# The weight numbers of the first layer, the order of its early transfers, and a new order of steps on every engine

## The chip, the cores and the metric

The kernel runs on all 8 cores of one Trainium2 chip. Each core works on an eighth of the batch and no core sends anything to another. The metric is the device time of the slowest core, in microseconds (us).

## What is computed

Six graph layers on `x` (64 graphs, 128 nodes, 384 features) with an adjacency matrix `adj` per graph. Each of four blocks reads a normalised, rectified copy of `x` and adds its result to `x`:

```
h = relu(layernorm(x));  x = x + digcn(h, adj)        # 2 layers, numbered 0 and 1
h = relu(layernorm(x));  x = x + attention(h, adj)    # 12 heads, layer 2
h = relu(layernorm(x));  x = x + directed(h, adj)     # 2 layers, 3 and 4
h = relu(layernorm(x));  x = x + attention(h, adj)    # 12 heads, layer 5, adj added to the scores

digcn layer:
  a    = softmax(h @ h.T / sqrt(384)) * adj, rows divided by their sum
  hl, hs, hr = h @ Wl.T + bl, h @ Ws.T + bs, h @ Wr.T + br
  ctx  = (a * upper) @ hl + diag(a) * hs + (a * lower) @ hr
  h    = relu(layernorm(ctx) * gain + offset)
```

The change touches the three weights of the first digcn layer: left (hl), self (hs) and right (hr).

## The kernel before

A core has 8 graphs, worked on as 4 pairs (0 to 3). Every product is made of three float16 matmuls (high by high, low by high, high by low part), in `parts`, lines 995 to 997. The whole program is a list of steps for each engine, written out by hand in `SCHEDULE`: a step is named kind.layer.pair, so `hr.0.2` is the right projection of layer 0 for pair 2. Steps of TensorE also carry their PSUM banks after an `@`. An engine issues its steps strictly in the order of its list, and waits by semaphore for what a step needs. All four pairs and neighbouring layers are interleaved.

The kinds that matter here. On SyncE (SP), which issues most transfers: `ldx` loads a pair of x (384 KB, line 386), `ldw.n` the weight number n (576 KB, line 393), `ldr.s` the bias rows of layer s (line 408), `ldt` the transposed adjacency (line 395), `lda` the adjacency (line 388), `dt` transposes attention weights by DMA. `ldw` is also issued by ScalarE (ACT) for later weights. A weight lands in one of two staging buffers, number n modulo 2, so `ldw.n` with n of 2 or more first waits for `wl` of weight n-2, which is the last reader of that buffer. The first two numbers don't wait.

A weight is used after two steps: `wh` on ACT (float16 high part, line 828) and `wl` on VectorE (DVE; low part, line 579). The high and low parts live in 8 slots. At the start a pair passes through: `x0` and `xa` on DVE (statistics, lines 592 and 603), `xv`, `xm`, `xp`, `xn` on GpSimd (POOL; lines 453, 478, 463, 487), `ln` on ACT (line 839), `T` on TensorE (PE; six transposes, line 1023), `Th` on ACT and `Tl` on DVE (line 608), then `u` (h by h) and the projections `hl`, `hr`, `hs` (18 matmuls each). `rs` scales the bias rows on ACT. `hlb`, `hrb`, `hsb` on DVE add biases (line 628), `hlh`, `hrh` on ACT and `hll`, `hrl` on POOL (line 551) split the result; `cx` uses it. `A` transposes attention, `am` on POOL masks it (line 506). `zy`, `zg`, `zo` and `xu` end a digcn layer; `lw` and `up` (POOL, `lw` in line 527) prepare masks for layers 3 and 4, `sb1` and `sb2` (DVE, `sb2` in line 733) the mask of layer 2. In the attention layers `sc` are score matmuls, `ma` their masked maxima, `ex` exponentials (line 951), `ph` on ACT or `dh` on DVE their high part, `pl` on POOL or `dl` on DVE the low part, `pv` the product with the values.

The number of a weight is its place in `weights`, given by `WEIGHT`; the host stacks them in that order in line 1132. Before, the order for layer 0 is left 0, self 1, right 2, and SP begins

```
ldx.0.1 ldx.0.0 ldw.0.0 ldx.0.2 ldx.0.3 ldt.0.2 ldr.0.0 ldw.2.0 ldw.1.0 ldt.0.0 lda.0.2 lda.0.1 ldw.4.0
```

ACT begins `ln.0.1 ln.0.0 wh.0.0 Th.0.0 Th.0.1 rs.0.0 wh.2.0 ln.0.2 hlh.0.0 wh.1.0 ln.0.3`, and PE `T.0.0 T.0.1 u.0.0 hl.0.0 hl.0.1 T.0.2 hr.0.0 T.0.3 u.0.1 hr.0.1`.

## Time and profile before

| | |
|---|---|
| median of 3 runs | 369.63 us (369.45 to 370.02) |
| the profiled execution | 367.1 us |
| its span on the slowest core (core 0) | 365.4 us |
| spans of the 8 cores | 362.2 to 365.4 us |
| busy share of that span: PE, DVE, ACT, POOL | 90%, 78%, 71%, 63% |
| HBM read and written | 16.79 MB, 1.57 MB |

A window row gives a stretch, then for PE, PE's weight loads, DVE, ACT and POOL the busy microseconds and instruction count in it, then the granted clock of PE (1.00 is 2.4 GHz, 0.5 is 1.2 GHz), the DMA engines' busy share and GB/s. A timeline row gives start, duration, engine, line, operation, what it writes and reads, and in brackets the idle time before it and who ended that. PE is busy nine tenths of the span; what a change can win lies in the remaining tenth and in its start, middle and end.

### The profile page before, as it was taken

The numbers are of one execution on the slowest core, as the hardware profiler recorded it, in microseconds if no ns is written. First come the engines' busy times: TensorE is split into PE (matmuls) and PEld (weight loads), VectorE is DVE, ScalarE is ACT, GpSimd is POOL, SyncE is SP. The second block draws the span as 40 slices with busy tenths as digits, with TensorE's granted clock in tenths as the row PEclk, the third lists the DMA queues.
The fourth block names the chain that finished last, engine by engine and source line by source line (L and its number), as shares of the span: only waits on it lengthen the run. The fifth ranks groups of instructions, "written<-read, shape, count | busy, mean of one in ns | idle before, by whom it ended". The sixth has DMA issues, their size and how long they took to land.

```text
span 365.4 us, 9143 instructions; the slowest of 8 cores (362.2 to 365.4 us)
## 1 busy us (share of the span) xinstructions
PE 330.4 (90%) x3440; PEld 246.3 (67%) x3440; DVE 285.7 (78%) x932; ACT 260.5 (71%) x575; POOL 229.1 (63%) x274
## 2 busy tenths in 40 slices
PE   0789999999999699889999899999999889989696
PEld 0556666666657367657778779877887658767464
DVE  3657869786697588997888577387488899999985
ACT  2578487856543579898997457567767679999960
POOL 4233655867887977878968552215546677999810
PEclk9999999999999989989999999999999989999999
DMA  7855332302014000894467503320200001777984
GB/s 199 214 153 190 88 109 54 91 2 65 2 22 131 0 4 2 146 152 90 85 157 145 97 4 110 120 70 0 67 2 1 2 2 25 130 111 103 168 167 172
DMA packets 57500, 31.53 MB, mean 86 GB/s; under 512 B 51696, under 2 KB 54000, under 8 KB 57456
## 3 DMA queue, kind: packets, MB, share of 16 engines
q1 hardware_dynamic: 55440, 23.68, 31.6%
q10 hardware_dynamic: 2016, 7.28, 6.6%
q8 instruction: 27, 0.44, 0.5%
q14 instruction: 17, 0.14, 0.1%
HBM read 16.79 MB, written 1.57 MB: 50 GB/s over the span
## 4 chain that ended last, share of the span: by engine, by line
PE 41%; DVE 17%; POOL 16%; ACT 13%; DMA 5%; issue 3%; SPq 3%; ACTq 0%; DVEq 0%; POOLq 0%
PE psum L995 13%; PE psum L997 12%; PE psum L996 12%; DVE scores L757 4%; ACT scores L951 4%; PE psum L1023 3%; ACT work L839 3%; SPq L417 3%; POOL rstd L463 2%; POOL er L557 2%; DVE stats L592 2%; DMA stage_w<-weights 2%; POOL aT_m L506 2%; DMA eT<-er 2%; ACT er L828 2%
## 5 line engine op out<-in xcount | busy, mean ns | idle before, releaser
L995 PE MATMUL psum<-w_hi,hT_hi 128*128 128x384 f16 x264 | 87.3, 331 | 4.4 <-DVE hT_lo L579 1.7
L996 PE MATMUL psum<-w_lo,hT_hi 128*128 128x384 f16 x264 | 87.0, 329 | 0.0
L997 PE MATMUL psum<-w_hi,hT_lo 128*128 128x384 f16 x264 | 86.9, 329 | 0.0
L995 PE MATMUL psum<-hT_hi,w_hi 128*128 128x256 f16 x288 | 79.3, 276 | 3.0 <-DVE work L799 1.0
L997 PE MATMUL psum<-hT_hi,w_lo 128*128 128x256 f16 x288 | 79.3, 275 | 0.0
L996 PE MATMUL psum<-hT_lo,w_hi 128*128 128x256 f16 x288 | 79.2, 275 | 0.0
L951 ACT ACTIVATE scores<-scores,max_h 128x128 f32<-128x128 f32 x192 | 59.5, 389 | 0.2
L551 POOL TENSOR_TENSOR p_lo<-work,p_hi 128x768 f16<-128x768 f32 x24 | 40.7, 1698 | 28.9 <-ACT p_hi L828 28.9
L557 POOL TENSOR_TENSOR er<-scores,er 128x512 f16<-128x512 f32 x37 | 43.2, 1180 | 11.4 <-ACT er L828 9.7
L828 ACT ACTIVATE p_hi<-work 128x768 f16<-128x768 f32 x32 | 26.6, 836 | 20.8 <-DVE work L628 9.9
L628 DVE SCALAR_TENSOR_TENSOR work<-psum,row 128x768 f32<-128x768 f32 x36 | 34.1, 950 | 9.3 <-PE psum L997 6.8
L1023 PE MATMUL psum<-ident,work 128*128 128x128 f32 x168 | 26.6, 299 | 15.6 <-ACT work L839 13.2
L995 PEld LDWEIGHTS psum<-w_hi,hT_hi 128*128 128x128 f16 x264 | 26.1, 99 | 21.0 <-DVE max_h L757 2.0
L997 PEld LDWEIGHTS psum<-w_hi,hT_lo 128*128 128x128 f16 x264 | 26.1, 99 | 17.7 <-issue 1.0
L996 PEld LDWEIGHTS psum<-w_lo,hT_hi 128*128 128x128 f16 x264 | 26.1, 99 | 15.4 <-issue 0.5
L1023 PEld LDWEIGHTS psum<-ident,work 128*128 128x128 f32 x168 | 21.1, 153 | 19.3 <-issue 15.1
L995 PEld LDWEIGHTS psum<-hT_hi,w_hi 128*128 128x128 f16 x288 | 28.4, 99 | 7.8 <-DVE work L799 1.1
L828 ACT ACTIVATE hT_hi<-psum 128x768 f16<-128x768 f32 (+1 forms) x32 | 22.9, 722 | 13.0 <-PE psum L1023 12.1
L579 DVE SCALAR_TENSOR_TENSOR p_lo<-psum,p_hi 128x768 f16<-128x768 f32 x24 | 22.5, 951 | 11.1 <-ACT p_hi L828 11.1
L996 PEld LDWEIGHTS psum<-hT_lo,w_hi 128*128 128x128 f16 x288 | 28.5, 99 | 3.7
L997 PEld LDWEIGHTS psum<-hT_hi,w_lo 128*128 128x128 f16 x288 | 28.4, 99 | 3.6
L839 ACT ACTIVATE work<-x_cur,shift,rstd 128x384 f32<-128x384 f32 x32 | 20.8, 697 | 13.5 <-POOL shift L487 13.4
(125 smaller groups left out, 874.0 us busy)
## 6 DMA issues: line engine op xcount, KB each, us to landing
stage_w<-weights ACTq DMA_DIRECT2D x10, 576.0 KB, 3.8
stage_w<-weights SPq DMA_DIRECT2D x9, 576.0 KB, 4.9
x_cur<-x SPq DMA_DIRECT2D x4, 384.0 KB, 6.8
out<-work SPq DMA_DIRECT2D x8, 192.0 KB, 2.0
row<-rows SPq DMA_DIRECT2D x1, 960.0 KB, 6.8
eT<-er SPq DMA_TRANSPOSE x48, 3.4
row<-rows SPq DMA_DIRECT2D x1, 576.0 KB, 13.2
row<-rows ACTq DMA_DIRECT2D x1, 576.0 KB, 3.9
```

The source lines that it names most:

```text
L551: last = nc.gpsimd.tensor_tensor(half(p_lo, p, k), work[:, p, :, :], half(p_hi, p, k), ALU.subtract)
L557: last = nc.gpsimd.tensor_tensor(er[:, j, c, 1, :, :], scores[:, j, R * c:R * c + R, :], er[:, j, c, 0, :, :], ALU.subtract)
L579: return nc.vector.scalar_tensor_tensor(out=dst, in0=src, scalar=scale, in1=hi, op0=ALU.mult, op1=ALU.subtract)
L628: last = nc.vector.scalar_tensor_tensor(out=work[:, p, :, :], in0=by_graph(job, s, p), scalar=PROJ, in1=wide(BIASED[kind], s), op0=ALU.mul ...
L757: last = nc.vector.tensor_tensor_reduce(scores[:, j, h, :], psum[:, b, c * P:(c + 1) * P], mask[:, p, j, :], SCALE[s], LOWEST, ALU.add, AL ...
L828: return nc.scalar.activation(dst, src, func, scale=scale)
L839: last = nc.scalar.activation(work[:, p, g, :], src[:, p, g, :], ACT.Relu if kind == "ln" else ACT.Identity, bias=shift[:, p, g:g + 1], sc ...
L951: last = nc.scalar.activation(scores[:, j, h, :], scores[:, j, h, :], ACT.Exp, bias=max_h[:, p, j, 1, h:h + 1])
L995: nc.tensor.matmul(dst, lhs[0], rhs[0], start=first, stop=False)
L996: nc.tensor.matmul(dst, lhs[0], rhs[1], start=False, stop=False)
L997: return nc.tensor.matmul(dst, lhs[1], rhs[0], start=False, stop=last)
L1023: return nc.tensor.transpose(dst, src, ident[:, :])
```

## The change

Right takes number 1 and self number 2. With that number the right weight goes to the second staging buffer and its load has no wait. All step lists are also planned anew, so that the order changes on every engine and in every layer. Of the steps, 61 of SP's 80 stand at another place, 92 of PE's 192, and about three quarters or more on ACT, DVE and POOL. Fifteen high parts of layers 2 and 5 and seven low parts change between engines: layer 2 has 20 `ph` on ACT instead of 18 and 4 `dh` on DVE instead of 6, 11 `dl` on DVE instead of 9 and 13 `pl` on POOL instead of 15; layer 5 has 19 `ph` instead of 20, 5 `dh` instead of 4, 1 `dl` instead of 2 and 23 `pl` instead of 22.

```diff
-WEIGHT = {("hl", 0): 0, ("hs", 0): 1, ("hr", 0): 2, ("hl", 1): 3, ("hs", 1): 4, ("hr", 1): 5,
+WEIGHT = {("hl", 0): 0, ("hr", 0): 1, ("hs", 0): 2, ("hl", 1): 3, ("hs", 1): 4, ("hr", 1): 5,
...
     "sync": (
-        "ldx.0.1 ldx.0.0 ldw.0.0 ldx.0.2 ldx.0.3 ldt.0.2 ldr.0.0 ldw.2.0 ldw.1.0 ldt.0.0 lda.0.2 lda.0.1 ldw.4.0 "
+        "ldx.0.0 ldx.0.1 ldx.0.2 ldw.0.0 ldx.0.3 ldr.0.0 ldw.1.0 ldt.0.3 ldt.0.2 lda.0.3 ldw.2.0 lda.0.0 lda.0.1 "
...
     "tensor": (
-        "T.0.0@01 T.0.1@23 u.0.0@0 hl.0.0@45 hl.0.1@67 T.0.2@45 hr.0.0@23 T.0.3@67 u.0.1@1 hr.0.1@23 u.0.3@0 "
+        "T.0.0@01 T.0.1@23 u.0.0@0 hl.0.0@45 u.0.1@1 hl.0.1@23 T.0.3@45 hr.0.0@67 T.0.2@23 hr.0.1@45 hs.0.0@67 "
...
     "scalar": (
-        "ln.0.1 ln.0.0 wh.0.0 Th.0.0 Th.0.1 rs.0.0 wh.2.0 ln.0.2 hlh.0.0 wh.1.0 ln.0.3 Th.0.2 hlh.0.1 un.0.0 Th.0.3 "
+        "ln.0.0 ln.0.1 Th.0.0 wh.0.0 Th.0.1 rs.0.0 ln.0.3 wh.1.0 ln.0.2 un.0.0 un.0.1 ue.0.0 Th.0.3 hlh.0.0 sm2.0.0 "
...
     "vector": (
-        "x0.0.1 xa.0.1 x0.0.0 xa.0.0 x0.0.2 wl.0.0 Tl.0.0 x0.0.3 um.0.0 xa.0.2 xa.0.3 Tl.0.1 hlb.0.0 wl.2.0 hlb.0.1 "
+        "x0.0.0 xa.0.0 x0.0.1 xa.0.1 x0.0.2 Tl.0.0 wl.0.0 x0.0.3 xa.0.3 xa.0.2 Tl.0.1 hlb.0.0 um.0.1 um.0.0 wl.1.0 "
...
+        "xn.0.3 hll.0.0 hll.0.1 hrl.0.0 am.0.0 am.0.1 cv.0.0 cm.0.0 cp.0.0 zn.0.0 hrl.0.1 hll.0.2 lw.3.0 am.0.2 "
...
-    w0 = [T(a["L0_gnn_W" + n][l]) for l in range(2) for n in "lsr"]
+    w0 = [T(a["L0_gnn_W" + n][l]) for l, order in enumerate(("lrs", "lsr")) for n in order]
```

Further places that the prediction speaks of. POOL begins `xv.0.0 xp.0.0 xm.0.0 xv.0.1 xn.0.0 xp.0.1 xm.0.1 xn.0.1`, where before each pair's four steps stood together. `lw.3.1` stood among the steps of layer 1 and `lw.3.2` at the start; now `lw.3.0`, `lw.3.2` and `lw.3.1` all stand among the steps of layer 0. `sb2.2.2` stood directly ahead of `x0.2.1` on DVE and now stands some 38 places earlier. `rs.3.0` stands 40 places earlier on ACT, in layer 2. On PE `pv0.2.0 pv1.2.0` now stand ahead of `sc0.2.2`, where they stood behind it, and ACT has `vh.2.0` and `ph11.2.0` ahead of the exponentials that `pv0.2.0` needs.

## Rows read from the trace of the kernel before

**Rows 1.** Spans and granted TensorE clock of three of the eight cores.
```profile
core 0: 365.4 us, clock 0.981
...
core 2: 365.2 us, clock 0.977
...
core 4: 362.2 us, clock 0.990
```

**Rows 2.** Windows by stage, core 0 (columns as said under the profile).
```profile
11.00:25.00 14.00, 11.64 (x79) 8.23 (x80) 8.63 (x16) 8.02 (x10) 4.33 (x10) 1.00 0.67 161
25.00:100.00 75.00, 75.00 (x561) 49.93 (x559) 58.45 (x144) 52.22 (x121) 47.07 (x50) 1.00 0.26 81
100.00:130.00 30.00, 25.69 (x204) 17.70 (x202) 22.56 (x65) 12.81 (x26) 25.53 (x29) 0.95 0.16 47
130.00:165.00 35.00, 31.65 (x415) 23.93 (x414) 31.93 (x142) 33.74 (x84) 26.87 (x28) 0.95 0.50 82
```

**Rows 3.** PE's waits in the first 100 us: total, times, longest.
```profile
PE psum L1023 <- ACT work L839: 12.7, 2, 11.0
```

**Rows 4.** Timeline of ACT, core 0: second `ln`, `rs.0.0`, `wh.2.0`.
```profile
9.55 1.30 ACT L839 ACTIVATE work<-x_cur,shift,rstd 128x384 f32<-128x384 f32 x2 [1.02 <-POOL shift L487]
...
17.08 1.16 ACT L828 ACTIVATE row<-row 128x1152 f32<-128x1152 f32 x1 [2.44 <-DMA row<-rows]
20.67 1.16 ACT L828 ACTIVATE w_hi<-stage_w 128x1152 f16<-128x1152 f32 x1 [2.43 <-DMA stage_w<-weights]
```

**Rows 5.** Timeline of PE, core 0: T.0.0 and T.0.1, u.0.0, hl.0.0, T.0.2.
```profile
11.00 2.79 PE L1023 MATMUL psum<-ident,work 128*128 128x128 f32 x12 [11.00 <-ACT work L839]
...
14.40 0.23 PE L995 MATMUL psum<-hT_hi 128*128 128x128 f16 x1 [0.61 <-DVE hT_lo L608]
...
15.42 0.33 PE L995 MATMUL psum<-w_hi,hT_hi 128*128 128x384 f16 x1
...
23.18 0.85 PE L1023 MATMUL psum<-ident,work 128*128 128x128 f32 x6 [1.74 <-ACT work L839]
```

**Rows 6.** Timeline of DVE, core 0: wl.0.0, Tl.0.0, x0.0.3.
```profile
11.94 1.36 DVE L579 SCALAR_TENSOR_TENSOR w_lo<-stage_w,w_hi 128x1152 f16<-128x1152 f32 x1 [0.44 <-ACT w_hi L828]
13.39 0.96 DVE L608 SCALAR_TENSOR_TENSOR hT_lo<-psum,hT_hi 128x768 f16<-128x768 f32 x1
14.27 1.01 DVE L592 BATCH_NORM_STATS2 stats<-x_cur 128x6 f32<-128x384 f32 x2
```

**Rows 7.** Timeline of POOL, core 0: the last of the four shifts (`xn.0.3`).
```profile
19.43 0.19 POOL L487 TENSOR_TENSOR shift<-nmean,rstd 128x2 f32<-128x2 f32 x1
```

**Rows 8.** Timeline of SP, core 0: issue of the bias rows and of weights 2, 1.
```profile
3.89 0.68 SPq L408 DMA_DIRECT2D row<-rows  x1
13.33 0.81 SPq L393 DMA_DIRECT2D stage_w<-weights  x2
```

**Rows 9.** DMA issues: those rows, and weight 2, KB, issue to landing.
```profile
row<-rows SPq DMA_DIRECT2D x1, 576.0 KB, 13.2
...
stage_w<-weights SPq DMA_DIRECT2D x1, 576.0 KB, 7.3
```

**Rows 10.** Timeline of PE on cores 2 and 4: T.0.2.
```profile
21.89 0.85 PE L1023 MATMUL psum<-ident,work 128*128 128x128 f32 x6 [0.56 <-ACT work L839]
...
20.87 0.82 PE L1023 MATMUL psum<-ident,work 128*128 128x128 f32 x6
```

**Rows 11.** Chain that ended last: start, duration, what; `lw.3.1` and `sb2.2.2` with neighbour.
```profile
87.50 0.73 POOL lower L527
...
115.23 1.78 DVE s_bias L733
```

**Rows 12.** ACT groups between 130 and 165 us: a high part of scores.
```profile
L828 ACT ACTIVATE er<-scores 128x512 f16<-128x512 f32 x11 | 6.6, 619 | 0.1
```

**Rows 13.** Windows of layer 2, cores 0 and 4.
```profile
160.00:164.00 4.00, 3.29 (x17) 2.37 (x18) 3.82 (x27) 3.97 (x13) 3.70 (x3) 0.62 1.19 158
...
160.00:164.00 4.00, 3.06 (x60) 2.46 (x58) 3.60 (x20) 3.32 (x9) 3.60 (x8) 1.00 0.95 181
```

189 rows, old and new, of the table SCHEDULE are left out of this document.

## The prediction

> **What bounds the kernel now.** I read the cores first, then windows by stage, then PE's waits, then the timelines of the first 26 us, last the chain of work. The profiled execution took 367.1 us, 1.7 more than the span of its slowest core 0, and 2.5 less than the median; I make the sum against it and carry the difference over to 369.63. The cores differ by 3.2 us although they do the same work [rows 1]. In the stage windows the reader is to see where PE is idle. It starts at 11.0 us; between 11 and 25 it is idle for 2.4 us; from 25 to 100 it is busy for 75.0 of 75.0; between 100 and 165 it is idle for 7.7 us, where POOL (25.5 of 30) and then ACT (33.7 of 35) are the fullest [rows 2]. So whatever brings PE's first 25 us forward is kept up to 100 us, and after that it is kept as far as POOL, DVE and ACT are fed by PE. POOL is: the chain passes through it from 87 us on, but its steps there work on what PE made.
>
> PE's two waits for line 1023 in the first 100 us are 12.7 us together: 11.0 for the first transpose and 1.7 for T.0.2 [rows 3, 5]. The second one is the interesting one. T.0.2 waits for ln.0.2 on ACT, and ACT has wh.2.0 ahead of that, which started at 20.67 after 2.43 us without work, released by the weight's landing [rows 4]. That load was issued only at 13.33 [rows 8], directly behind wl.0.0, whose end at 13.30 frees the buffer [rows 6], and needed 7.3 us [rows 9].
>
> **The start, worked out for core 0.** I take every duration from the same rows and only change the order.
> - Pair 0 is loaded first, and its normalisation also comes first on ACT. But xn.0.0 now stands behind xv.0.1 on POOL, which needs pair 1's statistics, so ln.0.0 starts at about 8.5. With 1.30 for it [rows 4] T.0.0 starts at 9.9 instead of 11.0. The steps from T.0.0's start to Tl.0.0's start took 13.39 - 11.00 = 2.4 us [rows 5, 6]; Tl.0.0 so starts at 12.3 and ends at 13.3. u.0.0 starts there, 1.1 us earlier than before (14.40) [rows 5].
> - wh.0.0 is now behind Th.0.0: 12.2 to 13.4. wl.0.0 is behind Tl.0.0, and takes 1.36 [rows 6]: 13.45 to 14.8. hl.0.0 starts at 14.85 instead of 15.42 [rows 5]. Weight 2, now self, is issued at 14.8 instead of 13.3. Nothing needs it before hs.0.0.
> - x0.0.3 follows at 14.85 and ends at 15.9, against 15.3 before [rows 6]. From that end to the end of the last shift POOL took 4.3 us [rows 7], 0.7 of which was lw.3.2, which is moved away. So xn.0.3 ends at about 19.0, and ln.0.3 runs from 19.0 to 20.3.
> - The right weight is issued behind the bias rows, in the burst, near 4.6. The bias rows landed at 3.89 + 13.2 = 17.1 [rows 8, 9]. Weight 2 landed at 13.33 + 7.3 = 20.6, 3.5 us after them, and weight 1, issued with it, about 1.5 us behind that. So the right weight should land between 17.1 + 1.5 = 18.6 (bytes alone) and 20.6 (as before). At 20.3, when ACT reaches wh.1.0, it is there or almost so. I take no wait; the upper end costs 0.3.
> - wh.1.0 20.3 to 21.45, wl.1.0 21.5 to 22.9. PE meanwhile: u takes 15.42 - 14.40 = 1.0, a projection 3.0, a transpose step 0.85 [rows 5], so hl.0.0 ends at 17.85, u.0.1 at 18.85, hl.0.1 at 21.85, T.0.3 at 22.7. hr.0.0 starts at 22.95. Before it started at about 24.0, when T.0.2 was over, and u.0.1 was not yet done. The lead is 0.9 to 1.0 in time and 1.0 in work: 1.9 us.
> - One new wait: wl.2.0 stands behind hrb.0.0, which stands behind hll.0.0 on POOL, and that behind hlh.0.0, which ACT now does only after ln.0.2, the exponentials of pair 0 and Th.0.3 (about 25.0). hlh, hll and hrb take 0.8, 1.65 and 0.95, wl.2.0 1.36: it ends at 30.1. PE is at hs.0.0 at about 29.6. I take 0.5 us, between 0 and 1.0. Queued behind it on PE are A.0.0 and u.0.2, on DVE Tl.0.2; none is late then. The lead left is 1.4 us on core 0.
>
> **The other cores.** Core 2 reached T.0.2 at 21.9 and core 4 at 20.9, against 23.2 on core 0 [rows 10]: their weight landed earlier. In the new order the landing is hardly waited for, so all cores get nearly the same start: the lead is 1.4 on core 0, about 0.5 on core 2, none on core 4. Since core 2's span is only 0.2 us shorter than core 0's [rows 1], the slowest core gains between 0.5 and 1.4; I take **1.0**.
>
> **The other moves of SP.** ldt.0.0 now waits in SP's queue behind wl.4.0, wl.3.0 and the 960 KB of layer 1's bias rows, and lw.3.0 needs it early. Placed by the rates above it lands about 10 us after wl.4.0, near 47 us, and POOL reaches lw.3.0 about when it lands. I cost it at nothing, since POOL was busy for only 47 of the 75 us around it [rows 2]; without that cover it would be a us or two on am.0.2. lda.0.0 and lda.0.1 behind the wait of weight 2 land near 23, before sm1.0.0.
>
> **Layers 1 and 2.** lw.3.1 is in the chain with 0.73 us and sb2.2.2 in the row with 1.78, of which it can be 0.48 (the other 1.3 are the statistics and the step beside it) [rows 11]. Both leave the crowded stretch. Together at most 1.2, at least nothing where another step takes their place; I take **0.7**. Against that ACT gets two more high parts in layer 2, 0.62 each [rows 12], and rs.3.0, which is a third of the 1.16 of rs.0.0 [rows 4]: 1.6 us at most, on an engine with 1.3 us idle in 35 [rows 2]. DVE loses two casts and gains two subtractions, POOL loses two. Half of it behind other waits, and less in layer 5 (one fewer): I take **0.5** given back, between -0.6 and 1.6. PE's order from 170 us on changes in places with no new wait that I can see: 0, between -1 and +1, by the size of the single waits just priced.
>
> **Sum:** -1.0 - 0.7 + 0.5 = -1.2 us: a profiled execution of about 365.9 and a median of **368.4**. Adding the ends gives -3.2 to +2.1 before the last term; all at one end is unlikely.
>
> **The rivals.**
> - *ACT becomes the bound of layer 2.* The 1.6 us are paid in full, and cancel what the start and POOL give: 369.6 to 369.9. For it: 33.7 of 35 busy. Against: ACT also waited 1.9 us there for a transpose. Chance 0.21.
> - *PE's gap at the first pv grows, and the clock falls (the slower side).* pv0.2.0 now stands ahead of sc0.2.2, while ACT has a `vh` and a `ph` (0.8 + 0.6) and an issue of 0.3 ahead of what pv needs: 1.7 us later, and the scores wait behind it. It decides once the gap at 157 us, already there, is longer by a us. Then ma.2.2 on DVE is late too. Cores 0 and 2 are the slowest, and core 0's granted clock is 0.62 between 160 and 164, core 4's 1.00 [rows 1, 13]: the lower level there costs 4 x (1 - 0.62) = 1.5 us. 1.7 + 1.5 - 1.7 (start and POOL) = +1.5: 371.1. The Trainium skill, "TensorE: Matmul & The Clock Gate", Part 1, says that the slow state is the default and activity lifts it; by that rule a reordering that only adds a gap also slows the work behind it, and this trace agrees on core 0. Chance 0.17.
> - *Everything lands.* The start gives its 1.4, POOL its 1.2, ACT takes nothing back, and the drop near 160 us goes away with a gap there, which gives a part of its 1.5: -2.9, 366.7. Chance 0.17.
> - *The change doesn't do what it says.* The burst is limited by its bytes, 576 KB more delay everything behind them, and the right weight lands at 22 or later. wh.1.0, ln.0.2 and hr.0.0 are all 2 us late, and the lead of 1.9 is gone: 369.6. Chance 0.07.
> - The forecast: 0.38.
>
> **How the numbers follow.** A measurement of this kernel can tell about 0.2% from no change, 0.74 us: faster is below 368.9, slower above 370.4. Of the forecast's 0.38 about 0.31 are below 368.9, and 0.07 within; with the 0.17 of the fourth case and 0.07 from mild forms of the two cases that end near zero, faster is 0.55. The rest of those is no change, 0.27. Slower is the clock case and a bad form of ACT's: 0.18. The range leaves out about one in ten at each end: 366.2 to 371.0.
>
> **What would show it.** Right: hr.0.0 starts near 23.0 on core 0 with u.0.1 done, the cores' T steps lie closer together, and ACT's wait for the weight is gone, while it waits for the bias rows still. PE stays 75 of 75 up to 100 us. The gap ahead of the first score matmul near 124 us comes earlier by about the lead and a little more. Wrong: a wait of wh.1.0 on its weight, a wait above 1 us at hs.0.0, POOL idle at lw.3.0, a longer gap near 157 us with a clock of 0.5 to 0.6 behind it on most cores, or spans whose spread stays at 3 us.

## The result and the profile after

The changed kernel takes **364.99 us** (median of 6 runs, 362.69 to 366.70) against 369.92 for the kernel before beside it: ratio **0.9885** (95% interval 0.9841 to 0.9930). Timed again with later experiments it gave 364.00 us, ratio 0.9874 (0.9832 to 0.9915). By the ratios it is 4.3 to 4.7 us faster; predicted were 1.2, with a lower end of 366.2. The direction was right, the size was not, and the time lies outside the range. All ratios here compare runs in the chip's fast state alone; in a slower state, in which the cores of one die show a lower clock, this program takes some 15 us or more longer, whatever the kernel.

The spans of the cores, first in the execution that goes with the result (366.7 us), then in the repeat's (362.64 us), answer to [rows 1]. In the first one core 2 is the slowest, and the reader sees that it isn't typical.

```profile
core 0: 359.1 us, clock 0.995
...
core 2: 364.9 us, clock 0.986
...
core 4: 358.6 us, clock 0.995
```

The repeat:

```profile
core 0: 359.0 us, clock 0.995
...
core 2: 358.3 us, clock 0.995
core 3: 360.9 us, clock 0.991
core 4: 359.5 us, clock 0.995
```

Windows of core 0, with the columns of [rows 2]; the first stretch begins where PE begins.

```profile
9.64:25.00 15.36, 14.74 (x109) 10.66 (x110) 9.83 (x20) 11.62 (x24) 3.18 (x9) 1.00 0.77 218
25.00:100.00 75.00, 73.95 (x540) 48.79 (x539) 59.99 (x144) 49.09 (x109) 50.96 (x52) 1.00 0.25 73
100.00:130.00 30.00, 26.77 (x251) 18.35 (x250) 24.32 (x81) 19.39 (x39) 27.04 (x34) 1.00 0.15 47
130.00:165.00 35.00, 30.98 (x445) 25.02 (x443) 31.86 (x146) 32.63 (x82) 27.83 (x27) 1.00 0.57 94
```

PE is idle for 0.6 us of its first 15 instead of 2.4, but no longer busy for all of 25 to 100: a us is missing. Between 100 and 130 it is idle for 3.2 instead of 4.3. ACT, which was to be given more to do in the last stretch, is busy for 32.63 of 35 instead of 33.74. The granted clock, last but two in each row, is 0.95 in the last two stretches of [rows 2] and 1.00 here; that turns out to matter.

To see where time is won I took, for each core, the moment at which PE has done a given amount of its work (its steps in order, each at its usual length), and compared the medians of the eight cores. Against the kernel before, the changed kernel is ahead by 1.4 us at 15 us of work, by nothing at 90, by 1.6 at 105, 2.6 at 120, 2.3 at 195 and 2.9 at the end; the repeat by 1.6, 0.1, 1.8, 3.3, 4.3 and 4.7. The experiments below use the same reading and call it the **lead**. It contains what waits cost and what a lower clock costs. Most of the gain is won in two steps between 90 and 120 us of work. There the timeline of core 0's PE has, before and after (start, duration, and in brackets the idle time and who ended it), first the kernel before:

```profile
119.32 0.34 PE L995 MATMUL psum<-w_hi,hT_hi 128*128 128x384 f16 x1 [1.18 <-DVE work L650]
...
127.27 0.30 PE L1106 MATMUL psum<-p_hi 32*128 32x128 f16 x4 [2.90 <-POOL p_lo L533]
```

and the changed one:

```profile
122.22 0.24 PE L1106 MATMUL psum<-p_hi 32*128 32x128 f16 x4 [0.92 <-POOL p_lo L533]
124.21 0.85 PE L1023 MATMUL psum<-ident,work 128*128 128x128 f32 x6 [1.31 <-ACT work L839]
```

The gap before `hs.1.3` (1.18) is gone. The one before `sc1.2.0`, the first scores of layer 2, fell from 2.90 to 0.92, and a new one of 1.31 stands behind it, before `T.2.1`. Together PE waits 2.23 us there instead of 4.08, on every core within 0.1: 1.85 less. The lead grows by more, by 2.6 to 3.2.

In the kernel before, the reason for the first is one DVE step. On core 0, DVE and POOL had here:

```profile
114.28 0.96 DVE L722 SCALAR_TENSOR_TENSOR x_cur<-work,x_cur 128x768 f32<-128x768 f32 x1 [0.77 <-POOL work L499]
115.15 1.86 DVE L733 SCALAR_TENSOR_TENSOR s_bias<-adj_s,beta_c,s_bias 128x256 f32<-128x256 f32 x1
...
114.46 2.27 POOL L551 TENSOR_TENSOR p_lo<-work,p_hi 128x768 f16<-128x768 f32 x1 [0.22 <-ACT p_hi L828]
```

`sb2.2.2` (L733) takes 1.86 us, although the same operation takes 0.47 elsewhere, and it ends 0.28 us after POOL's `hrl.1.3` (L551). `hrl.1.3` itself began inside `xu.1.1` (L722) and takes 2.27 instead of 1.64: counted from the end of `xu.1.1` (115.24) it is 1.5. It looks as if the second of each pair waits, inside its own duration, for the end of the first. In the changed kernel `sb2.2.2` stands 35 us earlier and takes 0.47. The experiments test that.

### The profile page after: what moved, and what is told of

Its sections match the earlier page's. It is cut to its first block, busy times and chain, and to the rows that moved or that the text cites. A ratio compares the mean times of both kernels' runs of the same rounds, so it can differ in the third digit from the quotient of the medians.

```text
span 364.9 us, 9146 instructions; the slowest of 8 cores (358.6 to 364.9 us)
## 1 busy us (share of the span) xinstructions
PE 330.2 (90%) x3440; PEld 245.1 (67%) x3440; DVE 288.0 (79%) x932; ACT 261.9 (72%) x576; POOL 232.9 (64%) x273
## 3 DMA queue, kind: packets, MB, share of 16 engines
HBM read 16.79 MB, written 1.57 MB: 50 GB/s over the span
## 4 chain that ended last, share of the span: by engine, by line
PE 54%; DVE 14%; ACT 11%; POOL 9%; issue 5%; DMA 5%; SPq 1%; POOLq 0%; DVEq 0%; ACTq 0%
PE psum L995 17%; PE psum L996 16%; PE psum L997 16%; PE psum L1023 4%; DMA eT<-er 4%; ACT scores L951 4%; DVE scores L757 3%; ACT work L839 2%; DVE abs_h L765 2%; POOL p_lo L533 1%; ACT p_hi L828 1%; DVE stats L592 1%; DVE hT_lo L608 1%; POOL er L557 1%; ACT er L828 1%
## 5 line engine op out<-in xcount | busy, mean ns | idle before, releaser
L551 POOL TENSOR_TENSOR p_lo<-work,p_hi 128x768 f16<-128x768 f32 x24 | 42.8, 1786 | 25.3 <-ACT p_hi L828 25.1
L557 POOL TENSOR_TENSOR er<-scores,er 128x512 f16<-128x512 f32 x36 | 42.4, 1187 | 10.4 <-ACT er L828 8.9
L628 DVE SCALAR_TENSOR_TENSOR work<-psum,row 128x768 f32<-128x768 f32 x36 | 34.2, 951 | 15.9 <-PE psum L997 15.6
L1023 PE MATMUL psum<-ident,work 128*128 128x128 f32 x168 | 25.7, 291 | 13.5 <-ACT work L839 11.5
L1023 PEld LDWEIGHTS psum<-ident,work 128*128 128x128 f32 x168 | 20.0, 148 | 17.6 <-issue 11.8
```

What stands on the lines that cost most here:

```text
L551: last = nc.gpsimd.tensor_tensor(half(p_lo, p, k), work[:, p, :, :], half(p_hi, p, k), ALU.subtract)
L557: last = nc.gpsimd.tensor_tensor(er[:, j, c, 1, :, :], scores[:, j, R * c:R * c + R, :], er[:, j, c, 0, :, :], ALU.subtract)
L628: last = nc.vector.scalar_tensor_tensor(out=work[:, p, :, :], in0=by_graph(job, s, p), scalar=PROJ, in1=wide(BIASED[kind], s), op0=ALU.mul ...
L1023: return nc.tensor.transpose(dst, src, ident[:, :])
```

## The experiments

### Three parts of the change, each alone

`number_alone`: the right weight gets number 1 in the kernel before.

```diff
-WEIGHT = {("hl", 0): 0, ("hs", 0): 1, ("hr", 0): 2, ...
+WEIGHT = {("hl", 0): 0, ("hs", 0): 2, ("hr", 0): 1, ...
-    sync: ... ldr.0.0 ldw.2.0 ldw.1.0 ...     scalar: ... rs.0.0 wh.2.0 ... wh.1.0 ...
+    sync: ... ldr.0.0 ldw.1.0 ldw.2.0 ...     scalar: ... rs.0.0 wh.1.0 ... wh.2.0 ...
-    vector: ... wl.2.0 hlb.0.1 wl.1.0 ...
+    vector: ... wl.1.0 hlb.0.1 wl.2.0 ...
```

> The kernel before with one part of the change: right is weight 1, self weight 2, the right load is issued in the burst without a wait, and wh and wl of the two are swapped; all other orders as before. Theory 'start': only the wait of ACT for the weight (2.4 us on core 0, 1.7 on core 4) goes; PE's gap before T.0.2 (1.74 us on core 0, 1.06 on core 5, none on core 4) closes, hr.0.0 moves from 23.9 to about 22.1 on core 0 and not at all on core 4; PE then is busy to 100 us, so the lead stays: -0.5 to -1.0 us on the time, ratio 0.997 to 0.999. Rival 'the whole gain is the early weight': -4 us, ratio 0.989. Rival 'burst is limited by its bytes': the weight lands at 22 or later and the time is the same or 1 us longer.

`sb2_early`: in the kernel before, only `sb2.2.2` is moved.

```diff
-    vector: ... cc.0.3 Al.1.0 cb.0.3 sm3.1.1 Tl.1.2 ca.0.3 wl.7.0 ... xu.1.1 sb2.2.2 x0.2.1 ...
+    vector: ... cc.0.3 Al.1.0 cb.0.3 sm3.1.1 Tl.1.2 ca.0.3 sb2.2.2 wl.7.0 ... xu.1.1 x0.2.1 ...
```

> The kernel before, with the one step sb2.2.2 of DVE moved from directly ahead of x0.2.1 to directly behind ca.0.3, some 40 steps earlier. Theory 'lock': at its old place it starts while POOL is in hrl.1.3, takes 1.86 us instead of 0.47 and stretches hrl.1.3 from 1.65 to 2.3; Al.1.3, am.1.3, kw.2.0 and the first scores sc1.2.0 all come 1.9 to 2.4 us earlier when it is gone, and the time is 1.5 to 2.3 us shorter, ratio 0.994 to 0.996. Rival 'it is worth its own 0.48 us' (the size in the prediction): sc1.2.0 0.5 us earlier, ratio 0.999.

`sb2_late`: the reverse, in the changed kernel.

```diff
-    vector: ... cb.0.3 sb2.2.2 ... xu.1.1 x0.2.1 Al.1.3 ...
+    vector: ... cb.0.3 ... xu.1.1 sb2.2.2 x0.2.1 Al.1.3 ...
```

> The changed kernel, with sb2.2.2 put back to directly ahead of x0.2.1. Theory 'lock': it meets hrl.1.3 there again, takes about 1.8 us, and sc1.2.0 comes 1.9 to 2.4 us later than in the changed kernel; the time is about 2 us above that of the changed kernel, ratio to the kernel before 0.993 to 0.996. Rival 'its own 0.48': sc1.2.0 0.5 later, ratio 0.989 to 0.991.

Measured: `number_alone` 370.42 us, ratio 1.0046 (1.0016 to 1.0077), slightly slower. `sb2_early` 367.06, ratio 0.9952 (0.9925 to 0.9979). `sb2_late` 365.54, ratio 0.9901 (0.9868 to 0.9933), with `sb2.2.2` at 1.86 us again beside POOL's 2.10; its lead at 120 us of work is 0.8 where the changed kernel has 2.6. `sb2_early` came as the theory of the lock said: the gap of 1.18 is gone, the one before `sc1.2.0` is 2.60, so PE waits 1.48 us less, and the ratio is worth 1.8 us. `sb2_late` is less plain. The gap before `hs.1.3` stays closed there, and another opens:

```profile
122.24 0.34 PE L995 MATMUL psum<-p_hi,aT_m 128*128 128x384 f16 x1 [1.04 <-DVE work L650]
```

With the 0.91 before `sc1.2.0` and the 1.31 before `T.2.1`, which are as in the changed kernel, PE waits 3.26 us instead of 2.23, 1.03 more. The time is 0.6 to 1.5 us above the changed kernel's two medians, and the ratio, 0.9901, lies where the rival had it (0.989 to 0.991), with an interval that holds the theory's 0.993 too. So one step that was priced at 0.48 us is worth 1.0 to 1.5 us of PE's waits; the lead puts 1.7 to 1.8 on it, the times 0.6 to 1.8.

In `sb2_early` the lead falls back later, by up to 2 us in layers 2 and 3. A part of that is the clock: on cores 0, 5 and 7 the granted clock falls to 0.5 near 203 us, which it does on no core of the kernel before.

In `number_alone` the gap before T.0.2 is gone, as it should be. The right weight is there early: ACT begins to cast it at 16.7 to 17.4 us, so the burst isn't held up by its bytes. A new gap of 1.68 us stands on cores 0, 2, 3, 4 and 6 before u.0.3. DVE of core 0 there, and POOL:

```profile
29.51 1.54 DVE L727 TENSOR_SCALAR s_bias<-adj_s 128x256 f32<-128x256 f32 x1 [0.51 <-DMA adj_s<-adj]
...
29.27 1.64 POOL L551 TENSOR_TENSOR p_lo<-work,p_hi 128x768 f16<-128x768 f32 x1 [2.86 <-ACT p_hi L828]
```

and of core 1, where the DVE step came 0.19 us ahead of POOL's and there is no such gap:

```profile
29.49 0.29 DVE L727 TENSOR_SCALAR s_bias<-adj_s 128x256 f32<-128x256 f32 x1
...
29.68 1.64 POOL L551 TENSOR_TENSOR p_lo<-work,p_hi 128x768 f16<-128x768 f32 x1 [2.86 <-ACT p_hi L828]
```

It is the same thing with another pair of steps: `sb1.2.0` waits for `hrl.0.0`, and `sm1.0.0`, which frees u.0.3's bank, stands behind it.

### Is it the number, once what is in its way is taken away?

`number_sb1_later` moves `sb1.2.0` and `sb1.2.3` behind `wl.3.0`; `number_sb1_adj` also loads the adjacency of pair 0 ahead of weight 4.

```diff
-    vector: ... sm1.0.1 sb1.2.0 sm1.0.0 sb1.2.3 sm3.0.0 hrb.0.1 Tl.0.2 wl.3.0 Al.0.0 ...
+    vector: ... sm1.0.1 sm1.0.0 sm3.0.0 hrb.0.1 Tl.0.2 wl.3.0 sb1.2.0 sb1.2.3 Al.0.0 ...
-    sync: ... lda.0.2 lda.0.1 ldw.4.0 lda.0.0 ...
+    sync: ... lda.0.2 lda.0.1 lda.0.0 ldw.4.0 ...      (number_sb1_adj alone)
```

> The kernel of number_alone, in which the right weight has number 1 and nothing else is moved, with two of DVE's steps, sb1.2.0 and sb1.2.3, moved behind wl.3.0. In number_alone the gap of 1.68 us before T.0.2 was gone, but a gap of 1.68 before u.0.3 stood in its place on cores 0, 2, 4 and 6, where sb1.2.0 ended only with POOL's hrl.0.0 (29.51 to 31.05 on core 0 against 29.27 to 30.90), with sm1.0.0, which frees u.0.3's bank, behind it; on core 1 sb1.2.0 began 0.2 before hrl.0.0, took 0.29, and there is no such gap. Theory (a DVE step whose data lie in SBUF stands still while POOL's cast runs): without sb1.2.0 in that place the gap before u.0.3 is under 0.3 on every core, PE leads the kernel before by 1.3 to 1.8 us at 30 us of its work, and the time is 367.6 to 369.0, ratio 0.996 to 1.000. Rival (the earlier right projections themselves crowd ACT or the banks): the gap before u.0.3 stays at over 1 us, and the time stays at 370.

> The kernel of number_sb1_later (right weight with number 1, sb1.2.0 and sb1.2.3 behind wl.3.0), with one issue of SP moved as well: the adjacency of pair 0 is loaded ahead of weight 4 instead of behind it. In number_sb1_later the gap before u.0.3 was gone on core 4 but stayed at 1.62 us on core 2 and 0.56 on core 0, where sm1.0.0 began at 31.5 and 29.4, late: the adjacency stands in SP's queue behind weight 4's wait for the low half of weight 2, which is now the self weight and converted later (issued at 24.0 to 24.4 us against 20.8 on core 4 before). Theory (two things took the gain of the number back, a DVE step caught behind POOL's cast and the adjacency behind that wait): no gap over 0.3 before u.0.3 on any core, lead 1.2 to 1.8 us at 30 us of PE's work, time 1.2 to 2 us under the kernel before, ratio 0.995 to 0.998. Rival (the earlier right projections crowd something else): the gap stays or appears elsewhere by 45 us of work, ratio 0.999 or above.

Measured: 369.77 us, ratio 1.0010 (0.9984 to 1.0036), and 369.63 us, ratio 1.0019 (0.9996 to 1.0042). In the first the gap was gone on core 4 and stayed at 0.56 on core 0 and at 1.62 on core 2, where DVE waited for the adjacency:

```profile
31.47 0.29 DVE L688 CUSTOM_DVE_ANT_0 at<-psum,adj_s 128x128 f32<-128x128 f32 x1 [1.89 <-DMA adj_s<-adj]
```

In the second it was gone everywhere (core 2 has 1.28 before A.0.0 instead). Both obstacles were there and went away when they were moved. No gain came, though 0.996 to 1.000 and 0.995 to 0.998 were expected; whether the loss of `number_alone` went away isn't shown, as the intervals overlap. In the old order of steps the number alone is worth nothing that these runs can measure.

### The number taken out of the changed kernel

`number_back`:

```diff
-WEIGHT = {("hl", 0): 0, ("hr", 0): 1, ("hs", 0): 2, ...
+WEIGHT = {("hl", 0): 0, ("hs", 0): 1, ("hr", 0): 2, ...
-    scalar: ... rs.0.0 ln.0.3 wh.1.0 ln.0.2 ... wh.2.0 ...     (wl, and 3 and 4, likewise)
+    scalar: ... rs.0.0 ln.0.3 wh.2.0 ln.0.2 ... wh.1.0 ...
     (on SP, ldw.4.0 ldt.0.1 come ahead of ldw.3.0)
```

> The changed kernel with the numbers of the self and right weights as before: the self weight is in the burst, the right weight waits for wl.0.0 and is issued at 14.4, and ACT's and DVE's casts of it keep their early places (the pairs of layer 1 that stand in the two buffers are exchanged too, so that nothing else waits for a buffer). All other orders as changed. Theory (the number gives the slowest core what was priced, about 1 us, since the landing of the right weight is what sets the cores apart): ACT waits 1 to 2.5 us before the cast of the right weight again, hr.0.0 starts at 23.0 to 24.5 on the later cores instead of 22.7, and the cores enter layer 1 (hl.1.0) as far apart as before, the last of them at 63.0 to 64.5 instead of 62.3; ratio 0.990 to 0.993. Rival (the start of the burst order is worth nothing, the later orders do it all): no core waits over 0.5, ratio 0.9865 to 0.989.

Measured: 364.81 us, ratio 0.9900 (0.9863 to 0.9937). ACT's wait for the weight is back, 1.40 us on core 4, 0.47 to 0.97 on five others and none on cores 0 and 6:

```profile
20.99 1.16 ACT L828 ACTIVATE w_hi<-stage_w 128x1152 f16<-128x1152 f32 x1 [1.40 <-DMA stage_w<-weights]
```

PE waits for it before hr.0.0 on five cores, 0.44 to 0.98 us, and not at all on cores 0, 6 and 7. The longest, core 5:

```profile
23.00 0.34 PE L995 MATMUL psum<-w_hi,hT_hi 128*128 128x384 f16 x1 [0.98 <-DVE w_lo L579]
```

The last core enters layer 1 (starts hl.1.0) at 62.1 us, no later than in the changed kernel. The ratio lies at the lower end of what the theory expected (0.990 to 0.993), and its interval holds what the rival expected (0.9865 to 0.989) as well. So the number is worth up to 1 us to a single core at hr.0.0, and nothing was seen of it on the last core at hl.1.0. What the start gives there comes of its other orders. The last core's start of hl.1.0 is at 62.5 to 64.9 us in eight profiled executions with the start of before (mean 63.6), and at 61.9 to 62.7 in five with the start of after (mean 62.3); the median cores differ by only 0.4. The last core gains **1.2 us** there. The cores didn't come closer together, though: their starts of hl.1.0 lie 2.4 us apart in the kernel before, 2.2 and 2.7 in the two executions of the changed one, while those of hr.0.0 are 2.4 apart before and 1.0 after.

### Two steps that exclude one another

`sb2_one_ahead`: `sb2.2.2` moved by one place in the kernel before.

```diff
-    vector: ... hrb.1.3 xu.1.1 sb2.2.2 x0.2.1 ...
+    vector: ... hrb.1.3 sb2.2.2 xu.1.1 x0.2.1 ...
```

> The kernel before with sb2.2.2 moved by one place, ahead of xu.1.1. In the kernel before it began inside POOL's hrl.1.3 (115.15 and 114.46 on core 0) and ended only 0.3 us after it; hrl.1.3 itself had begun inside xu.1.1 and took 2.27 instead of 1.65. In the new place it begins at about 113.6, inside zo.1.1 (112.4 to 114.2). Theory (a POOL step and a DVE step that both read SBUF exclude one another for a whole instruction, who starts first goes first): sb2.2.2 ends 0.3 us after zo.1.1, so takes about 0.9, and of xu.1.1 and hrl.1.3, which now become ready together at 114.5, one takes its usual time and the other stands: either hrl.1.3 takes 2.3 to 2.6 again, or xu.1.1 ends after hrl.1.3 and takes about 2.5. Rival (a slow place in that stretch, or only casts disturb): sb2.2.2 takes 0.47, xu.1.1 0.96 and hrl.1.3 1.65.

Core 0, DVE and then POOL (`zo.1.1`, `hrl.1.3`):

```profile
111.53 0.94 DVE L628 SCALAR_TENSOR_TENSOR work<-psum,row 128x768 f32<-128x768 f32 x1
112.38 1.09 DVE L733 SCALAR_TENSOR_TENSOR s_bias<-adj_s,beta_c,s_bias 128x256 f32<-128x256 f32 x1
113.40 0.95 DVE L722 SCALAR_TENSOR_TENSOR x_cur<-work,x_cur 128x768 f32<-128x768 f32 x1
...
111.37 1.82 POOL L499 TENSOR_TENSOR work<-work,row 128x768 f32<-128x768 f32 x1
113.42 2.42 POOL L551 TENSOR_TENSOR p_lo<-work,p_hi 128x768 f16<-128x768 f32 x1 [0.23 <-ACT p_hi L828]
```

`sb2.2.2` ends 0.28 us after `zo.1.1`; the DVE step ahead of it (L628, one input in PSUM) runs inside `zo.1.1` in its usual 0.94. `hrl.1.3` starts 0.02 us after `xu.1.1`, and is longer than usual by nearly the whole of it: 2.42 against 1.64. Both came as expected, on all eight cores. The single run took 366.71 us.

`wl3_later` and `sb1_2_later` apply this to the changed kernel. There `wl.3.0` took 2.81 us instead of 1.35, and `hl.0.2` waited 0.97 for its bank behind it, which is the us that PE lacks between 25 and 100.

```diff
-    vector: ... sb1.2.2 Tl.0.2 wl.3.0 sm3.0.1 Al.0.0 hrb.0.1 hsb.0.0 ...
+    vector: ... sb1.2.2 Tl.0.2 sm3.0.1 Al.0.0 hrb.0.1 wl.3.0 hsb.0.0 ...     (wl3_later)
-    vector: ... wl.2.0 sb1.2.2 Tl.0.2 wl.3.0 ... sb1.2.1 sb1.2.0 Al.0.1 ...
+    vector: ... wl.2.0 Tl.0.2 wl.3.0 ... sb1.2.1 sb1.2.0 sb1.2.2 Al.0.1 ...  (sb1_2_later)
```

> The changed kernel, with wl.3.0 of DVE moved from ahead of sm3.0.1, Al.0.0 and hrb.0.1 to behind them. In the changed kernel wl.3.0 starts while POOL is in hrl.0.0 and takes 2.8 us instead of 1.35; hrb.0.1 behind it frees the banks of hl.0.2, and PE has a gap of 0.97 us there. Theory 'lock': the gap closes and the time is 0.7 to 1.0 us below that of the changed kernel, ratio to before 0.985 to 0.988. Rival: hrb.0.1 meets another wait there, no gain, ratio 0.9885.

> The changed kernel with one DVE step moved: sb1.2.2 from before Tl.0.2 to behind sb1.2.0, 13 us later. In the changed kernel it took 1.74 us instead of 0.29 (28.19 to 29.93 on core 0) while POOL's hll.0.1 ran (27.08 to 29.78), and pushed wl.3.0 onto hrl.0.0, where it took 2.81 instead of 1.35; a gap of 0.97 before hl.0.2 was the end of that. Theory (the two stand still for one another): hll.0.1 and wl.3.0 take under 2.2 and under 1.8 us, hrb.0.1 ends some 1 us earlier, the gap before hl.0.2 is gone, and the lead at 45 us of PE's work is 0.9 us more than the changed kernel's; time 363.5 to 364.8, ratio 0.985 to 0.989. Rival (POOL's steps are slow by themselves, or ACT's hrh.0.0 sets the end): hll.0.1 stays at 2.7 and the gap at hl.0.2 over 0.7.

Changed kernel, core 0, DVE and POOL:

```profile
28.19 1.74 DVE L727 TENSOR_SCALAR s_bias<-adj_s 128x256 f32<-128x256 f32 x1
29.85 0.95 DVE L608 SCALAR_TENSOR_TENSOR hT_lo<-psum,hT_hi 128x768 f16<-128x768 f32 x1
30.72 2.81 DVE L579 SCALAR_TENSOR_TENSOR w_lo<-stage_w,w_hi 128x1152 f16<-128x1152 f32 x1
...
27.08 2.70 POOL L551 TENSOR_TENSOR p_lo<-work,p_hi 128x768 f16<-128x768 f32 x1 [1.20 <-ACT p_hi L828]
30.67 1.64 POOL L551 TENSOR_TENSOR p_lo<-work,p_hi 128x768 f16<-128x768 f32 x1 [0.89 <-ACT p_hi L828]
```

`sb1_2_later`, the same:

```profile
30.10 1.36 DVE L579 SCALAR_TENSOR_TENSOR w_lo<-stage_w,w_hi 128x1152 f16<-128x1152 f32 x1
...
27.29 2.69 POOL L551 TENSOR_TENSOR p_lo<-work,p_hi 128x768 f16<-128x768 f32 x1 [1.20 <-ACT p_hi L828]
30.88 2.08 POOL L551 TENSOR_TENSOR p_lo<-work,p_hi 128x768 f16<-128x768 f32 x1 [0.90 <-ACT p_hi L828]
```

When `wl.3.0` begins first (30.10, 0.78 ahead) it takes 1.36 us and POOL's cast stretches to 2.08; when POOL begins 0.05 us ahead, as above, POOL takes its 1.64 and `wl.3.0` 2.81. `hll.0.1` stayed at 2.69, against what was expected: it is held by `wl.2.0`, whose 1.34 us begin 0.15 ahead of it, not by `sb1.2.2`. `wl3_later` is at 363.78 us, ratio 0.9864 (0.9839 to 0.9890), `sb1_2_later` at 363.78, ratio 0.9838 (0.9804 to 0.9872). In both the gap before hl.0.2 is closed and another opens. In `wl3_later` it is 0.99 before hs.0.1, as `wl.3.0` now meets `am.0.0` (3.39 us for two of 1.15), and 0.86 to 1.57 before T.1.0 on four cores. In `sb1_2_later` it is 0.57 to 2.09 before T.1.0 on cores 1, 2, 4 and 7, since on ACT `wh.6.0` waited for its weight, with `sm2.0.2` behind it. That wait on core 4 of `sb1_2_later`:

```profile
44.12 1.16 ACT L828 ACTIVATE w_hi<-stage_w 128x1152 f16<-128x1152 f32 x1 [3.87 <-DMA stage_w<-weights]
```

`sb1_2_wh6_later` moves that step too.

```diff
-    scalar: ... hrh.0.1 wh.6.0 sm2.0.2 sm4.0.2 ue.0.3 hlh.0.2 wh.5.0 ...
+    scalar: ... hrh.0.1 sm2.0.2 sm4.0.2 ue.0.3 hlh.0.2 wh.6.0 wh.5.0 ...
```

> The kernel of sb1_2_later with one step of ACT moved: wh.6.0 from behind hrh.0.1 to behind hlh.0.2. In sb1_2_later the gap before hl.0.2 was gone, but on four cores wh.6.0 began only at 43 to 44 us, with the landing of weight 6, with sm2.0.2 and all behind it, and T.1.0 came 0.6 to 2.1 us late. Theory (the landing of weight 6 held the lead back): no gap over 0.3 before T.1.0, lead against the kernel before 1.3 to 1.8 at 45 us of PE's work where the changed kernel has 0.1, time 362.6 to 363.6, ratio 0.981 to 0.985. Rival (POOL's am.0.0 and am.0.1 come late by themselves): the gap before T.1.0 stays on cores 1, 4 and 7, ratio 0.984 or above.

Measured: no gap before T.1.0, a lead of 1.3 at 45 us of work where the changed kernel has 0.1, as expected, and 363.75 us, ratio 0.9856 (0.9828 to 0.9884): not better than without it, though 362.6 to 363.6 was expected. All three are below the changed kernel's 364.0 to 365.0, but their intervals overlap with its own; that one of them beats it isn't shown.

### POOL's share

`sb2_lw_early` moves `lw.3.1` out of the chain as well, `sb2_pool_kw` instead the steps directly before `kw.2.0`.

```diff
-    gpsimd: ... hll.1.0 hrl.1.0 ... cv.1.0 lw.3.1 cp.1.0 ...
+    gpsimd: ... hll.1.0 lw.3.1 hrl.1.0 ... cv.1.0 cp.1.0 ...              (sb2_lw_early)
-    gpsimd: ... am.1.3 cv.1.2 qw.2.0 ... xp.2.1 xm.2.1 xn.2.1 zn.1.2 kw.2.0 ...
+    gpsimd: ... am.1.3 qw.2.0 cv.1.2 ... xp.2.1 zn.1.2 kw.2.0 xm.2.1 xn.2.1 ...   (sb2_pool_kw)
```

> The kernel of sb2_early with lw.3.1 moved as well, on POOL from behind cv.1.0 (in the chain, 87 us) to behind hll.1.0 (about 70 us), where POOL had been idle. Theory (POOL's own work between 87 and 124 us sets kw.2.0 and so sc1.2.0, and what is taken out of it there arrives in full): the lead at 120 us of PE's work is 0.5 to 0.8 us more than sb2_early's 1.7 against its own start, the gap before sc1.2.0 2.6 to 2.0, ratio 0.993 to 0.995. Rival (POOL waits for ACT's casts between, which take the 0.73 up): lead and gap as in sb2_early, ratio 0.995 to 0.997.

> The kernel of sb2_early with three of POOL's steps moved as in the changed kernel: qw.2.0 one place ahead, and xm.2.1 and xn.2.1 (about 0.25 us each, and a little between them) from before kw.2.0 to behind it. lw.3.1 having given nothing in sb2_lw_early (gap before sc1.2.0 2.59, as without it), this is the other thing that differs on the way to sc1.2.0. Theory (kw.2.0 is late because of what POOL does directly before it): gap before sc1.2.0 2.0 to 2.2 instead of 2.6, lead at 120 us of work 0.4 to 0.6 more than at 105, ratio 0.993 to 0.995. Rival (kw.2.0 waits for ACT's kh.2.0): gap 2.6.

Measured: `sb2_lw_early` 366.98 us, ratio 0.9939 (0.9911 to 0.9967). The gap before `sc1.2.0` is 2.60 on every core, the same as in `sb2_early`, and the lead grows by the same 1.7 between 90 and 120 us of work: PE got nothing of `lw.3.1` there. The ratio lies in the range of the theory (0.993 to 0.995), but its interval holds `sb2_early`'s 0.9952. `sb2_pool_kw` has a ratio of 0.9967 (0.9925 to 1.0010), where 0.993 to 0.995 was expected, the gap at 1.95 nearly as expected, and 1.32 before T.2.1 behind it, whose shift was the step moved back. The order before `kw.2.0` only moved the wait.

### Cuts through the order

Five kernels take one kernel's order up to a moment and the other's behind it.

```diff
+    after_first_136, after_first_218: orders of after for steps started by 136, 218 us, then those of before
+    after_from_98, after_from_178, after_from_258: orders of before by 98, 178, 258 us, then those of after
```

> The changed kernel's orders for all that has started by 136 us (layers 0 and 1 and the start of layer 2), and for all later steps the orders of the kernel before. Theory 1 (the gain is made up to the first scores of layer 2, 2.3 us, and kept, and something less than 1 us is won again between layers 4 and 5): median of the cores' leads 2.0 to 2.6 at 195 us of PE's work and at the end, time 367.0, ratio 0.992 to 0.995. Theory 2 (most of the gain is in the later orders, planned anew, and the early lead is lost in layers 2 and 3 without them, as with sb2.2.2 moved alone): the lead falls below 1 us by 195 us of work, ratio above 0.997. Theory 3 (the later orders give nothing): ratio 0.9885, as of the changed kernel.

> The changed kernel's orders for all that has started by 218 us (layers 0 to 2 and the start of layer 3), and behind it the orders of the kernel before. With 136 us in place of 218 the ratio was 0.9921, and the lead fell from 2.8 us at 120 us of PE's work to 1.4 at 150. Theory 1 (the rest of layer 2 keeps the lead only in its new order, and the later layers give 0.5 net): the lead stays 2.0 to 2.8 from 135 us of work on, ratio 0.9885 to 0.991. Theory 2 (what the rest gives is in layers 4 and 5): lead 1.4 at the end, ratio 0.992.

> The kernel before for all that has started by 98 us (layer 0 and most of layer 1, with its start and its number of the right weight), and the orders of the changed kernel for all later steps; sb2.2.2, which the changed order has earlier, comes right behind the cut. Theory (the start is worth 1.2 us to the slowest core and the rest of the gain comes behind 98 us): the cores enter layer 1 as before (the last at 62.7 to 64.2), the median lead goes from nothing at 90 us of PE's work to 1.6 at 105, 2.6 at 120 and 2.9 at 180; ratio 0.990 to 0.993 against 0.9885. Rival (without the start the later orders don't fit, and gaps come back): ratio 0.996 or above, with a gap of its own behind the cut.

> The kernel before for all that has started by 178 us, and for all that comes later (the rest of layer 2, layers 3 to 5) the orders of the changed kernel. A cut at 258 us made a gap of its own, 5.1 us before hh.4.2, as the two orders didn't fit there; at 178 us only two steps change places across the cut. Theory 1 (the later orders give 0.7 to 1.5 us by themselves, as the changed kernel was 1.3 us faster than its first 136 us with the old orders behind them): lead 0.7 to 1.5 at the end of PE's work, won between 255 and 315 us of it, ratio 0.996 to 0.998. Theory 2 (it came of the clock or of the lead before): ratio 0.999 to 1.001.

> The kernel before for all that has started by 258 us, and behind it, for the end of layer 4 and layer 5, the orders of the changed kernel (the right weight keeps number 2 and its wait). Theory 1 (the new orders of layer 5 give 0.9 to 1.2 us by themselves, wl.17.0 among them): ratio 0.9965 to 0.998, the lead 0 up to 240 us of PE's work and 0.6 to 1.2 at the end. Theory 2 (what showed there came of the earlier lead): ratio 1.000, lead under 0.3.

> The changed kernel itself, on the same chip and beside the same runs of the kernel before as the two others, so that the cut at 98 us is compared with the whole change directly. Ratio 0.985 to 0.991; the cores enter layer 1 within 2.5 us of each other, the last at 62.0 to 62.6. If the start's gain were chance of one execution, the last core would be at 63 or later.

Only `after_first_136` has no large gap at its cut: 366.12 us, ratio 0.9921 (0.9895 to 0.9947), a lead of 2.8 at 120 us of work, 1.4 from 195 on and 1.3 at the end, where 2.0 to 2.6 was expected. By the ratio about two thirds of the gain (2.9 of 4.3 to 4.7 us) is in the first 136 us, by the lead between a quarter and a half. The other four made a gap of their own at the cut (3.2, 3.4, 3.8 and 5.1 us), on every core, and so their ratios (1.0052 for 218, 1.0003 for 98, 1.0105 for 178, 1.0159 for 258) give no verdict on the orders. The gap of `after_from_98`, core 4:

```profile
108.63 0.32 PE L995 MATMUL psum<-w_hi,hT_hi 128*128 128x384 f16 x1 [3.44 <-DVE zsum L688]
```

None of the four met the ratio that its theory expected. What stands away from their cuts can be read. `after_first_218` leads by 3.7 at 195 us of work, so the rest of layer 2 keeps and adds to the lead in its new order and loses half of it in the old one. In `after_from_178` the later orders win 1.5 between 195 and 315 us of work and give 1.0 back at the end; the changed kernel itself wins 1.2 and gives 0.6 back. The first 0.9 of it shows between 255 and 270. Which step does it was not tried. `after_again` gave the expected ratio; its last core enters layer 1 at 62.7 us, 0.1 later than expected.

## Why the prediction missed

**The start (predicted -1.0 for the slowest core): near in size, not in its cause.** The last core enters layer 1 1.2 us earlier, over several executions; the median core 0.4. On core 0 the steps came where they were placed: T.0.0 at 9.60 (9.9 said), u.0.0 at 13.01 (13.3), hl.0.0 at 14.46 (14.85), hr.0.0 at 22.0 (22.95), and ACT runs `wh.1.0` without a wait:

```profile
19.45 1.15 ACT L828 ACTIVATE w_hi<-stage_w 128x1152 f16<-128x1152 f32 x1
```

The weight was given as what the slow cores wait for, and with that wait gone all cores were to get nearly the same start. `number_back` brings the wait back, and the last core is no later; the cores are as far apart at hl.1.0 as before. That the size came out near is in part luck. The wait of 0.5 us at hs.0.0 didn't come. One did behind Tl.0.2, where the prediction said "none is late then": `wl.3.0` on DVE, 1.46 us too long, and with it the gap of 0.97 at hl.0.2. It takes most of the lead away on the median core.

**The relief of POOL and DVE before layer 2 (predicted -0.7): this term failed.** Its two rows were taken from the chain [rows 11], but their prices were wrong. `lw.3.1` (0.73) gave PE nothing in `sb2_lw_early`. `sb2.2.2` was priced at 0.48, with "the other 1.3 are the statistics and the step beside it". There is no such other step: it is one instruction of 1.86 us, nearly 1.4 of which are a wait inside it for POOL's `hrl.1.3`. Moving it alone in the kernel before takes 1.48 us of waits from PE and 1.8 us from the time; putting it back into the changed kernel adds 1.03 us of waits.

A third collision, in no term of the sum, stands in the same stretch. In the kernel before, core 4, DVE (`wl.9.0`) and POOL (`xn.2.0`):

```profile
103.05 1.35 DVE L579 SCALAR_TENSOR_TENSOR w_lo<-stage_w,w_hi 128x1152 f16<-128x1152 f32 x1
...
102.52 0.71 POOL L463 TENSOR_TENSOR rstd<-var_e,power 128x2 f32<-128x2 f32 x1
103.31 1.14 POOL L487 TENSOR_TENSOR shift<-nmean,rstd 128x2 f32<-128x2 f32 x1
```

and in the changed one:

```profile
103.88 1.35 DVE L579 SCALAR_TENSOR_TENSOR w_lo<-stage_w,w_hi 128x1152 f16<-128x1152 f32 x1
...
103.77 0.19 POOL L487 TENSOR_TENSOR shift<-nmean,rstd 128x2 f32<-128x2 f32 x1
103.92 1.87 POOL L463 TENSOR_TENSOR rstd<-var_e,power 128x2 f32<-128x2 f32 x1
```

A step of 0.19 us took 1.14: it ended at 104.45, just behind the DVE step of 1.35 that ran beside it (to 104.40). ACT's `ln.2.0` waits for it, behind that `hlh.1.3`, and POOL's way to `kw.2.0`, the releaser of `sc1.2.0`. It is 1.14 to 1.16 long on every core of the ten kernels with the old order there, and 0.19 to 0.20 in all with the new one, where `cp.1.1` stands in its place, 1.87 long, and `ln.2.0` doesn't wait for it. No run moved `xn.2.0` alone. What it gave can be bounded: with `sb2.2.2` moved PE still waits 2.60 us in that stretch, in the changed kernel 0.92 and 1.31, so this collision and all other orders there give 0.4 us of waits together, or 0.8 with `sb2.2.2` at its old place (3.26 against 4.08). The lead grows by 1.0 to 1.5 between 105 and 120 us of work in most kernels with the new order (by 0.1 in `sb2_late`), but 0.6 to 1.2 of that is the clock, as said below.

The Trainium skill, "SBUF — State Buffer", section "Who interferes with whom", states that a VectorE instruction with two SBUF inputs contends with a GpSimd instruction that reads SBUF, and that whoever issues first gets the shared ports for the whole instruction. The traces agree in these four places, with 1.86, 2.27, 2.81 and 1.14 us for the one that came second. They don't where a 128x2 step of POOL came first: the first `wl.9.0` above began 0.18 us before such a step ended (102.52 to 103.23) and took its usual 1.35. There the measurement decides. The DVE step with one input in PSUM (L628 inside `zo.1.1`, 0.94) keeps its length, which agrees too. `sb1` has a single input, in SBUF, and still waited (1.54, 1.74); the same section names this kind of operation among those that can take both ports. I priced every moved step by its own usual duration, and never asked what stood beside it on the other engine.

**The clock (no term in the sum, and a rival for the slower side): it gave 1.5 to 2 us.** The row of core 0 between 120 and 135 us, in the kernel before and then in the changed one:

```profile
120.00:135.00 15.00, 11.82 (x133) 7.86 (x132) 10.52 (x49) 9.57 (x20) 12.19 (x20) 0.89 0.01 2
...
120.00:135.00 15.00, 11.77 (x155) 8.90 (x153) 12.75 (x64) 14.38 (x30) 12.28 (x17) 1.00 0.01 2
```

In the kernel before all eight cores have 0.89 there: the clock falls to its lower level, 1.2 GHz, near 126 us, where PE has just waited 2.90 us before `sc1.2.0`. In the changed kernel, where it waits 0.92 and 1.31, five cores have 0.89 and in the repeat two; the others have 1.00.

Near 160 us the clock falls on three cores before and on one core in the two executions of the changed kernel together. Of the other runs, those with the old order in layer 2 have such a fall on three to six cores, those with the new one on one at most. A fall costs a core up to 15 x 0.11 = 1.7 us. Half of the time that PE is busy at the lower clock is lost by it: that is 3.9 us on the mean core of the kernel before, 2.4 in the changed one and 1.9 in the repeat. Up to 120 us of work it is 1.6, 1.0 and 0.4. The mean clocks of all runs that the ratios use say the same: 0.988 in the kernel before and 0.993 and 0.994 in the changed one, which over 361 us is, as an estimate, 1.8 to 2.2 us. It is 0.988 in `sb2_early` too, whose gap is still 2.60. No run changes the clock alone, so that shorter waits keep it up is read from these rows and not shown; and the length of a single wait doesn't decide it, as core 4 of the kernel before waits 1.31 us at 157 and keeps its 1.00 [rows 13], while core 0 waits 1.01 at 160.7 and loses it.

**ACT's share in layer 2 (predicted +0.5): not seen.** ACT is busy for 32.63 of the 35 us. The lead goes from 2.6 at 120 us of work to 2.3 at 195 in one execution and from 3.3 to 4.3 in the other, with the clock in both.

**The later orders (predicted 0, between -1 and +1): -0.4 to -0.6 by the lead,** within its bounds, between 195 us of work and the end. By the ratios all that comes behind 136 us, with the rest of layer 2 and its clock, is worth 1.4 to 1.7 us; the intervals overlap.

**The sum,** by what was measured: the start 1.2 (on the last core), PE's waits before layer 2 1.85, of which `sb2.2.2` is 1.0 to 1.5, and the clock 1.5 to 2, together 4.6 to 5.1, against 4.3 and 4.7 by the two ratios. The terms are read on different cores, so that they nearly close shows their sizes and proves none; the waits of `sb2.2.2` alone are tested. The predicted upper end was added up wrongly as well: -0.5 + 0 + 1.6 is +1.1 and not +2.1.

**The rivals:** the clock case had the right thing in view, with the wrong sign. pv0.2.0 came 6 us earlier on core 0, and its granted clock there is 1.00 where it was 0.62 [rows 13]:

```profile
160.00:164.00 4.00, 3.15 (x28) 2.62 (x28) 3.28 (x27) 3.65 (x9) 3.76 (x6) 1.00 1.03 190
```

The fall still happens on single cores: core 2 has 0.93 in 165 to 215 us in the first execution, behind a wait of 3.10 us before pv1.2.1, and is the one that makes it 366.7 us; in the repeat it has 1.00 and no such wait. "Everything lands" (366.7) was the nearest: it had the drop near 160 us go away, but `sb2.2.2` priced as in the sum and the fall near 126 us left in.
